# Four decoder layers in one kernel: overlapped transposes at the attentions' ends, and layer 4's keys and values worked out inside layer 3

## The chip, the core and the metric

The kernel runs on one core of a Trainium2 chip as one program. A core has a matrix engine (TensorE, PE in the profile; PEld is its weight load), a vector engine (VectorE, DVE), an engine for functions of one input (ScalarE, ACT), a general one (GpSimd, POOL) and a queue engine that only issues transfers (SyncE, SP). Each engine runs its own list of instructions in order, and semaphores order them against each other. The metric is the device time of one execution in microseconds (us). For the kernel before, three runs gave 942.36, 943.34 and 943.76 us.

## What is computed

x is 4 batches of 512 tokens of 128 numbers, the context 4 x 77 rows of 96. Four layers follow each other, and each is a cross attention and a mixture of 8 experts, both added to x:

```python
x = x + xattn_0(layernorm(x), ctx)   # 16 heads of 64
x = x + ffn_0(layernorm(x))          # 8 experts, all of them dense, top 2, and a shared one
x = x + xattn_1(layernorm(x), ctx)   # 8 heads of 128
x = x + ffn_1(layernorm(x))          # top 2 of 8, tokens gathered by expert
x = x + xattn_2(layernorm(x), ctx, mask)  # 16 heads, one null key, LayerNorm of the output
x = x + ffn_2(layernorm(x))          # top 2 of 8, dense
x = x + xattn_3(layernorm(x), ctx)   # 16 heads of 8, with biases
x = x + ffn_3(layernorm(x))          # top 2 of 8, tokens gathered by expert

def xattn(x, y):                     # q, k, v by heads
    q, k, v = x @ wq, y @ wk, y @ wv
    attn = softmax(q @ k.T * scale)
    return (attn @ v) @ wo
```

The keys and values depend on the context alone, not on x. The kernel uses this: it folds the weights together ahead of the tokens, queries' weights into the keys (tile G) and output weights into the values (tile VW).

## The kernel before

The code counts layers as l = 0 to 3; the text says layer 1 to 4. The tokens are 16 tiles of 128 (T = 16, TPB = 4 tiles in a batch). Nothing is scheduled by a tool: each engine's list is written by hand in a block of its own, and for each layer has the functions `attention`, `front` (LayerNorm of x into RW, its transposes into XTA, and the router's products, "gates"), `router`, and the experts.

**Attention.** A tile is one or two units (`HALVES`: 1 unit in layer 2, 2 in the others) of 8 x 77 scores. For each unit TensorE makes the scores in PSUM (L683, in layer 4 L677), VectorE takes the largest and subtracts it (L1669, L1680, L1676), ScalarE takes the exponential (L1169), VectorE sums it (L1686), GpSimd normalises (L1415), TensorE turns the probabilities into PSUM (`transpose_p`: L692, four chunks in bank 4, L697, the fifth in bank 5), ScalarE copies them to SBUF (`p_out`: PT, L1155 and L1157), and TensorE multiplies with VW (`project`, L714). VectorE adds the result to x (L1703) and takes statistics (`stats`, L1653). In layer 3 the output has a LayerNorm of its own: ScalarE squares it (`o_square`), GpSimd takes the power (`o_pow`), VectorE scales it (L1707) and GpSimd adds it to x (`o_add`, L1427). Transposes run two tiles behind the scores (three in layer 2), so at the end of an attention 4 units (3 in layer 2) are left with transposes and projections alone:

```python
for t in range(T - lag, T):
    for hf in range(H):
        transpose_p(t, t % GROUP[l], hf, lambda: pe.wait_ge(xtb_ready, t0 + T))
        for j in keys_between(l, t, hf):
            keys(l + 1, j)
        project(t, t % GROUP[l], hf)
```

PSUM and PT hold one turned unit, so a unit's projection waits for the copy of its own transposes. The products for the next layer's keys (L560, 8 chunks of 308 columns; 1 chunk for layer 4) stand between the two.

**The end of an attention on VectorE.** Variances of the first 12 tiles (8 small operations; GpSimd takes the power, L1360), then the normalised rows RW of 12 tiles (L1649 x12), then the last tiles' additions and statistics, the variances of the last 4 tiles, and RW of those. TensorE turns RW (L786), ScalarE copies XTA (L1222, L1224), TensorE makes the gates (L773), and the router's chain of small operations runs on VectorE. Where TensorE would sit idle the code has products without use, `fill(n, bank)` (L547).

**From layer 3 to layer 4.** After its router, layer 3 has its dense experts (`experts2`, L918 to L934, in a loop). GpSimd splits the transposed input into two halves (XAL, L1482) after `front`; after the router's end it scales weights, makes layer 4's key blocks (G, L1387) and value blocks (`blocks3`, L1399): the 128 value rows times a mask of 8 heads, for 4 batches x 2 halves. The tile for them, VB3, has room for two, so that the third waits until TensorE has used the first. After the experts TensorE runs `project_values(3)`: 8 units of 5 products (L634) and a bias row (L637), each copied to VW by ScalarE (L1125, L1130). Only then does ScalarE load its table for Exp and normalise the first tile (L1138), and TensorE turn it (L655). LayerNorm of layer 4 is one part of 16 tiles (`PARTS[6]`), behind the value blocks on GpSimd.

## Time and profile before

| | |
|---|---|
| three runs | 942.36, 943.34, 943.76 us |
| the profiled execution | 940.32 us, span 938.5 us |
| busy: PE, PEld, DVE, ACT, POOL | 88%, 69%, 62%, 43%, 45% of the span |
| layer 1: attention, then front, router and experts | from 41.2, from 142.3 us |
| layer 2: the same | from about 250, from 328.9 us |
| layer 3: the same | from 472.5, from 580.6 us |
| layer 4: the same | from 668.7, from 770.5 us |

The profiled execution is 1.8 us longer than its span. Busy time says which engine has much work; it does not say what the time waits for. For this the chain of waits is read, which goes back from the last instruction to what released each one. The stages follow each other on x, so that the stretches between attention and experts, where one engine waits for the next, are as much part of the time as the stretches in which TensorE is busy throughout.

### The profile page before, as it was taken

The numbers are of one execution on the slowest core, as the hardware profiler recorded it, in microseconds if no ns is written. First come the engines' busy times: TensorE is split into PE (matmuls) and PEld (weight loads), VectorE is DVE, ScalarE is ACT, GpSimd is POOL, SyncE is SP. The second block draws the span as 40 slices with busy tenths as digits, with TensorE's granted clock in tenths as the row PEclk, the third lists the DMA queues.
The fourth block names the chain that finished last, engine by engine and source line by source line (L and its number), as shares of the span: only waits on it lengthen the run. The fifth ranks groups of instructions, "written<-read, shape, count | busy, mean of one in ns | idle before, by whom it ended". The sixth has DMA issues, their size and how long they took to land.

```text
span 938.5 us, 15863 instructions
## 1 busy us (share of the span) xinstructions
PE 828.4 (88%) x5155; PEld 645.6 (69%) x5155; DVE 577.9 (62%) x1348; ACT 407.3 (43%) x943; POOL 421.6 (45%) x400
## 2 busy tenths in 40 slices
PE   8999999999879867899799997899899984799990
PEld 4778886888757643456757776578577762499990
DVE  2298885455548865222399996444489877355544
ACT  6655556222255514334646654322466640234430
POOL 1444444355313517636545565400444440667751
PEclk9999999999999985999999999999999996799996
DMA  9800000766040001134500000000200023321115
GB/s 312 281 1 0 0 1 3 273 216 233 1 168 1 1 1 44 51 97 142 163 20 0 0 1 1 1 1 0 102 1 1 1 44 103 38 33 30 45 35 146
DMA packets 35659, 60.81 MB, mean 65 GB/s; under 512 B 4194, under 2 KB 25220, under 8 KB 33554
## 3 DMA queue, kind: packets, MB, share of 16 engines
q1 hardware_dynamic: 30994, 52.03, 16.7%
q0 software_dynamic: 4608, 8.02, 3.7%
q8 instruction: 35, 0.57, 0.2%
q14 instruction: 22, 0.18, 0.1%
HBM read 46.12 MB, written 15.38 MB: 66 GB/s over the span
## 4 chain that ended last, share of the span: by engine, by line
PE 55%; issue 13%; DVE 13%; POOL 9%; ACT 6%; DMA 4%; POOLq 0%; DVEq 0%; SPq 0%; ACTq 0%
PE PS L714 8%; PE PS L999 5%; PE PS L683 4%; PE PS L634 3%; POOL slots L1531 3%; PE PS L862 3%; PE PS L692 3%; POOL PR L1415 3%; PE PS L547 2%; PE PS L982 2%; PE PS L934 2%; PE PS L983 2%; PE PS L984 2%; DVE X L2077 2%; PE PS L988 2%
## 5 line engine op out<-in xcount | busy, mean ns | idle before, releaser
L1415 POOL TENSOR_TENSOR PR<-PR,RI 128x616 f32<-128x616 f32 (+1 forms) x112 | 136.8, 1222 | 198.8 <-DVE RI L1697 198.8
L714 PE MATMUL PS<-VW,PT 128*128 128x128 f32 (+5 forms) x1120 | 151.4, 282 | 16.9 <-ACT PT L1155 8.2
L714 PEld LDWEIGHTS PS<-VW,PT 128*128 128x128 f32 (+2 forms) x1120 | 133.8, 191 | 38.1 <-issue 12.1
L1155 ACT ACTIVATE PT<-PS 128x512 f32<-128x512 f32 x112 | 66.8, 596 | 125.0 <-PE PS L697 125.0
L1669 DVE TENSOR_REDUCE MX<-PS 128x8 f32<-128x616 f32 (+1 forms) x112 | 88.8, 793 | 47.5 <-PE PS L683 39.7
L683 PE MATMUL PS<-G,XTB 128*128 (+3 forms) x320 | 100.8, 438 | 1.5 <-DVE PR L1680 1.4
L2055 DVE TENSOR_TENSOR HS<-PS,GS 128x384 f32<-128x384 f32 (+2 forms) x80 | 42.4, 530 | 86.7 <-ACT GS L1296 86.5
L1686 DVE TENSOR_REDUCE RS<-PR 128x8 f32<-128x616 f32 (+1 forms) x112 | 88.7, 792 | 10.0 <-ACT PR L1169 6.3
L1169 ACT ACTIVATE PR<-PR 128x616 f32<-128x616 f32 (+1 forms) x112 | 81.1, 724 | 29.7 <-DVE PR L1680 23.3
L683 PEld LDWEIGHTS PS<-G,XTB 128*128 128x128 f32 x320 | 56.0, 195 | 42.8 <-issue 41.4
L547 PE MATMUL PS<-FILL 128*128 128x512 bf16 x227 | 63.9, 429 | 8.7 <-DVE X L2077 4.4
L1296 ACT ACTIVATE GS<-PS 128x384 f32<-128x384 f32 (+2 forms) x80 | 37.5, 469 | 76.0 <-PE PS L984 52.5
L692 PE MATMUL PS<-CN,PR 128*128 128x128 f32 x448 | 67.5, 273 | 1.2 <-POOL PR L1415 1.2
L1680 DVE TENSOR_TENSOR PR<-PS,MX 128x616 f32<-128x616 f32 (+1 forms) x80 | 63.5, 793 | 0.1
L1456 POOL TENSOR_TENSOR PR<-PR,GS 128x512 f32<-128x512 f32 x32 | 40.9, 1279 | 49.0 <-ACT GS L1252 49.0
L1497 POOL DMA_INDIRECT XS<-slots,GID x40 | 42.1, 1053 | 38.6 <-DVE SID L1828 26.8
L634 PE MATMUL PS<-AW,VB 128*128 128x128 f32 (+2 forms) x432 | 53.6, 279 | 4.3 <-ACT VB L1107 2.6
L634 PEld LDWEIGHTS PS<-AW,VB 128*128 128x128 f32 (+2 forms) x432 | 49.6, 189 | 7.5 <-ACT VB L1107 3.2
L692 PEld LDWEIGHTS PS<-CN,PR 128*128 128x128 f32 x448 | 52.8, 141 | 2.3 <-POOL PR L1415 1.7
L1514 POOL DMA_INDIRECT made<-YS,SID x40 | 42.0, 1049 | 24.3 <-ACT YS L1307 14.5
L1360 POOL TENSOR_TENSOR SM<-SM,NH 128x12 f32<-128x12 f32 (+2 forms) x13 | 25.3, 1947 | 60.3 <-DVE SM L1619 30.6
L547 PEld LDWEIGHTS PS<-FILL 128*128 128x128 bf16 x227 | 24.3, 113 | 36.4 <-issue 16.9
(266 smaller groups left out, 1760.1 us busy)
## 6 DMA issues: line engine op xcount, KB each, us to landing
VW<-slots SPq DMA_DIRECT2D x8, 1024.0 KB, 6.4
made<-XS SPq DMA_DIRECT2D x2, 2048.0 KB, 20.2
AW<-in_aw SPq DMA_DIRECT2D x2, 2048.0 KB, 8.4
AW<-slots SPq DMA_DIRECT2D x4, 1024.0 KB, 5.1
RW<-made SPq DMA_DIRECT2D x16, 256.0 KB, 4.8
WS<-in_ew SPq DMA_DIRECT2D x8, 384.0 KB, 3.3
WK<-in_ew SPq DMA_DIRECT2D x3, 768.0 KB, 5.8
WG<-in_ew SPq DMA_DIRECT2D x3, 768.0 KB, 10.8
```

Of the source, the lines that this page charges most:

```text
L547: mm(PS[:, bank, :], FILL[:, 0:P], FILL[:, :], start=True, stop=True)
L634: op = mm(acc, lhs, AW[:, w0 + j * P:w0 + (j + 1) * P], start=(n == 0), stop=(n == len(ws) - 1 and not bias))
L683: op = mm(flat[:, a:z], lhs[:, par, :], g[:, a:z], start=True, stop=True)
L692: mm(PS[:, 4, c * P:(c + 1) * P], src[:, c * P:(c + 1) * P], ident, is_transpose=True, start=True, stop=True)
L714: op = mm(acc, PT[0:m, c, :], VW[0:m, batch_of(t), hf * 5 + c, :], start=(hf == 0 and c == 0), stop=end)
L999: op = mm(PS[:, 4 + (k * G + g) % 2, j * P:(j + 1) * P], HS[:, q, j * P:(j + 1) * P], w_down[:, (2 * H + c) * P:(2 * H + c + 1) * P], star ...
L1155: A(PT[:, 0:4, :], PS[:, 4, :].rearrange("p (c n) -> p c n", n=P), ACT.Copy).then_inc(pte_ready, 1)
L1169: A(p, p, ACT.Exp).then_inc(exp_ready, 1)
L1415: g.tensor_tensor(p, p, RI[:, q, :].unsqueeze(2).to_broadcast([P, 8, KEYS[l]]), ALU.mult).then_inc(prob_ready, 1)
L1669: v.tensor_reduce(mx, scored(q), AX.X, ALU.max).then_inc(max_ready, 1)
L1680: v.tensor_tensor(prview(l, ph * H + hf), scored(q), MX[:, q, :].unsqueeze(2).to_broadcast([P, 8, KEYS[l]]), ALU.subtract).then_inc(sub_re ...
L1686: v.tensor_reduce(RS[:, q, :], prview(l, ph * H + hf), AX.X, ALU.add).then_inc(sum_ready, 1)
```

## The change

At an attention's end each unit's transposes go ahead of the projection of the unit before (`turn_last`), into banks 4 and 5 or 2 and 3 in turn, and PT has two sides. Keys of layers 2 and 3 are no longer made between those units, but half of them ahead of batch 0 and half ahead of batch 1 in `front`; the fills ahead of batch 3 go (in layer 4, fills stand ahead of batches 0 and 1). VectorE makes RW of 4 tiles ahead of the last tile's update (8 ahead of the last two tiles' in layer 3), and the rest after the last variances. Layer 4's keys and value rows are made in tile 1 of layer 3's attention, its value blocks there (5 of 8) and after the split of the input (3), in a tile BL3 that holds all eight; its products are made ahead of batch 2 in layer 3's `front` (3 units) and ahead of the router's sums (5 units, in place of 16 fills). LayerNorm of layer 4 has two parts, the first inside the experts, whose loop on VectorE is written out.

```diff
-PARTS = [[(0, TPB), (TPB, T)] if stage == 4 else [(0, T)] if stage % 2 == 0 else [(0, T - TPB), (T - TPB, T)] for stage in range(8)]
+PARTS = [[(0, TPB), (TPB, T)] if stage == 4 else [(0, T // 2), (T // 2, T)] if stage == 6 else [(0, T)] if stage % 2 == 0 else [(0, T - TPB), (T - TPB, T)] for stage in range(8)]
...
+                    sp.wait_ge(gk_done, B)
...
-        def keys_between(l, t, hf):
-            if l == 3:
+        def keys_in_front(l, b):
+            if l >= 2 or b > 1:
                 return []
-            n, i = LAG[l] * HALVES[l], (t - (T - LAG[l])) * HALVES[l] + hf
-            return range(i * CHUNKS[l + 1] // n, (i + 1) * CHUNKS[l + 1] // n)
+            n = CHUNKS[l + 1]
+            return range(b * (n // 2), n // 2) if b == 0 and n > 1 else range(n // 2, n) if b == 1 else []
...
+            def value_rows3():
+                mm(PS[:, 4, 0:B * NK], AW[0:CD, P:2 * P], CT[:, :], start=True, stop=True).then_inc(p_mm, 1)
+            def project_values(l, first=0, units=None):
...
                 if l == 3:
-                    pe.wait_ge(e_mul, SLOT0[3])
+                    pe.wait_ge(upd_done, 3 * T)
...
-                                lhs = VB[:, j, col:col + m] if l < 3 else VB3[:, col:col + m]
+                                lhs = VB[:, j, col:col + m] if l < 3 else BL3[:, u * 8 * NK + P * c:u * 8 * NK + P * c + m]
...
                 if l == 3:
                     pe.wait_ge(gk_done, B)
+                    pe.wait_ge(e_mul, SLOT0[3])
+                    pe.wait_ge(e_acc, DOWN2 + B)
...
+                    if l == 2 and isinstance(t, int) and t == 1:
+                        keys(3, 0)
+                        value_rows3()
+                    if l == 2 and isinstance(t, int) and t == lag:
+                        pe.wait_ge(p_ev, values_made(3))
...
-                for t in range(T - lag, T):
-                    for hf in range(H):
-                        transpose_p(t, t % GROUP[l], hf, lambda: pe.wait_ge(xtb_ready, t0 + T))
-                        for j in keys_between(l, t, hf):
-                            keys(l + 1, j)
-                        project(t, t % GROUP[l], hf)
+                units = [(t, hf) for t in range(T - lag, T) for hf in range(H)]
+                def turn_last(i):
+                    t, hf = units[i]
+                    u, bank_ = t * H + hf, 4 - 2 * (i % 2)
+                    pe.wait_ge(prob_ready, u0 + u + 1)
+                    if i % 2 == 0:
+                        pe.wait_ge(xtb_ready, t0 + T)
+                    if i == 1:
+                        pe.wait_ge(sub_ready, u0 + T * H)
+                    else:
+                        pe.wait_ge(pte_last, u0 + u - (1 if i else 0))
+                    src = PR[:, (t % GROUP[l]) * H + hf, :]
+                    for c in range(4):
+                        mm(PS[:, bank_, c * P:(c + 1) * P], src[:, c * P:(c + 1) * P], ident, is_transpose=True,
+                           start=True, stop=True)
+                    m = rows_of(l, 4)
+                    mm(PS[0:m, bank_ + 1, 0:P], src[:, 4 * P:4 * P + m], ident, is_transpose=True,
+                       start=True, stop=True).then_inc(pt_ready, 1)
+                turn_last(0)
+                for i, (t, hf) in enumerate(units):
+                    if i + 1 < len(units):
+                        turn_last(i + 1)
+                    project(t, t % GROUP[l], hf, i % 2)
...
-                    if b == B - 1:
-                        fill({0: 6, 1: 7, 2: 11, 3: 3}[l], 2)
+                    for j in keys_in_front(l, b):
+                        keys(l + 1, j)
+                    if l == 3 and b < 2:
+                        fill((4, 6)[b], 2)
+                    if l == 2 and b == 2:
+                        project_values(3, 0, 3)
...
                 if l == 2:
-                    fill(16, 2)
...
-                    pe.wait_ge(p_ev, values_made(3))
+                    pe.wait_ge(p_ev, PREP0[4])
...
+                if l == 2:
+                    project_values(3, 3)
+                if l < 2:
...
-                def p_out(t, hf):
+                def p_out(t, hf, side):
                     act.wait_ge(pt_ready, u0 + t * H + hf + 1)
-                    A(PT[:, 0:4, :], PS[:, 4, :].rearrange("p (c n) -> p c n", n=P), ACT.Copy).then_inc(pte_ready, 1)
+                    bank_ = 4 - 2 * side
+                    A(PT[:, side, 0:4, :], PS[:, bank_, :].rearrange("p (c n) -> p c n", n=P), ACT.Copy).then_inc(pte_ready, 1)
                     m = rows_of(l, 4)
-                    A(PT[0:m, 4, :], PS[0:m, 5, 0:P], ACT.Copy).then_inc(pte_last, 1)
+                    A(PT[0:m, side, 4, :], PS[0:m, bank_ + 1, 0:P], ACT.Copy).then_inc(pte_last, 1)
...
+                        if l == 2 and hf == 0 and isinstance(t, int) and t == 1:
+                            keys(3, 0)
+                            value_rows3()
+                        if l == 3 and hf == 0 and isinstance(t, int) and t == 3:
+                            act.wait_ge(shift_ready, shifts_before(l) + 2)
...
+            def block3(u):
+                pool.wait_ge(p_mm, PREP0[3])
                 pool.wait_ge(p_ev, values_made(3))
...
+                w, b, hf = 8 * NK, u // 2, u % 2
+                g.tensor_tensor(BL3[:, u * w:(u + 1) * w].rearrange("p (h k) -> p h k", k=NK),
+                                KV[:, 1, b * NK:(b + 1) * NK].unsqueeze(1).to_broadcast([P, 8, NK]),
+                                headmask[:, 8 * hf:8 * hf + 8].unsqueeze(2).to_broadcast([P, 8, NK]), ALU.mult).then_inc(vb_ready, 1)
...
                     for hf in range(H):
+                        if l == 2 and last(t) and hf == H - 1:
+                            o_pow(T - lag - 1, (T - lag - 1) % 2)
                         normalise(t, ph, hf)
+                        if l == 2 and isinstance(t, int) and 3 <= 2 * t + hf < 8:
+                            block3(2 * t + hf - 3)
...
                     o_add(T - lag - 2, (T - lag - 2) % 2)
+                    o_add(T - lag - 1, (T - lag - 1) % 2)
...
+                if l >= 2:
+                    powers(2 * l, 1)
...
+                    for u in range(5, 2 * B):
+                        block3(u)
...
-                    blocks3()
...
+                if l == 2:
+                    begin_update(T - lag - 1, (T - lag - 1) % 2)
                 variances(2 * l + 1, 0)
                 if l == 2:
                     end_update(T - lag - 2, 0)
-                for t in range(T - lag - 1, T):
+                if l != 2:
+                    begin_update(T - lag - 1, (T - lag - 1) % 2)
+                end_update(T - lag - 1, (T - lag - 1) % 2)
+                if l == 2:
+                    front(l, 0, 2 * TPB)
+                for t in range(T - lag, T):
+                    if l != 2 and t == T - 1:
+                        front(l, 0, TPB)
                     begin_update(t, t % 2)
                     end_update(t, t % 2)
-                    if t == T - lag - 1:
-                        front(l, 0)
+                variances(2 * l + 1, 1)
+                front(l, 2 * TPB if l == 2 else TPB, T - TPB)
+                front(l, T - TPB, T)
...
-                with dve.Fori(0, B // 2) as r:
+                for r in range(B // 2):
                     for m in range(2 * N):
                         gated(2 * r, m)
                         if m == N:
                             outputs(2 * r, 0)
+                        if r and m == 1:
+                            variances(6, 0)
+                        if r and m == 3:
+                            shifts(3, 0)
```

**TensorE from the end of layer 2's attention to the gates.** CN,PR are the transposes of the probabilities, VW,PT the projections, CTM,AW the keys of layer 3, CN,RW the transposes of the rows, FB,XTA the gates. Before:

```order
L697 MATMUL PS<-CN,PR 104x128
L560 MATMUL PS<-CTM,AW 128x308 x3
L714 MATMUL PS<-VW,PT 128x128 x5
L692 MATMUL PS<-CN,PR 128x128 x4
L697 MATMUL PS<-CN,PR 104x128
L560 MATMUL PS<-CTM,AW 128x308 x3
L714 MATMUL PS<-VW,PT 128x128 x5
L786 MATMUL PS<-CN,RW 128x128 x8
L773 MATMUL PS<-FB,XTA 128x8 x4
L786 MATMUL PS<-CN,RW 128x128 x4
L773 MATMUL PS<-FB,XTA 128x8 x4
L547 MATMUL PS<-FILL 128x512 x7
```

and now:

```order
L785 MATMUL PS<-CN,PR 128x128 x4
L788 MATMUL PS<-CN,PR 104x128
L720 MATMUL PS<-VW,PT 128x128 x5
L785 MATMUL PS<-CN,PR 128x128 x4
L788 MATMUL PS<-CN,PR 104x128
L720 MATMUL PS<-VW,PT 128x128 x10
L563 MATMUL PS<-CTM,AW 128x308 x4
L821 MATMUL PS<-CN,RW 128x128 x4
L563 MATMUL PS<-CTM,AW 128x308 x4
L821 MATMUL PS<-CN,RW 128x128 x4
L804 MATMUL PS<-FB,XTA 128x8 x4
L821 MATMUL PS<-CN,RW 128x128 x4
```

The keys have left the units and stand around the first transposes of rows, and a unit's transposes stand ahead of the projection of the one before. The 7 fills are gone.

**TensorE from layer 3's gates (FA,XTA) to the router's sums (RT,CN).** AW,BL are the products of layer 4's value blocks. Before:

```order
L786 MATMUL PS<-CN,RW 128x128 x8
L773 MATMUL PS<-FA,XTA 128x8 x4
L786 MATMUL PS<-CN,RW 128x128 x4
L773 MATMUL PS<-FA,XTA 128x8 x4
L547 MATMUL PS<-FILL 128x512 x11
L786 MATMUL PS<-CN,RW 128x128 x4
L773 MATMUL PS<-FA,XTA 128x8 x4
L547 MATMUL PS<-FILL 128x512 x2
L773 MATMUL PS<-FA,XTA 128x8 x4
L599 MATMUL PS<-CT,AW 128x308
L547 MATMUL PS<-FILL 128x512 x16
L813 MATMUL PS<-RT,CN 128x256
```

and now, from the second gates on:

```order
L804 MATMUL PS<-FA,XTA 128x8 x4
L821 MATMUL PS<-CN,RW 128x128 x4
L804 MATMUL PS<-FA,XTA 128x8 x4
L549 MATMUL PS<-FILL 128x512 x2
L804 MATMUL PS<-FA,XTA 128x8 x4
L638 MATMUL PS<-AW,BL 128x128 x4
...
L638 MATMUL PS<-AW,BL 104x128
L638 MATMUL PS<-AW,BL 128x128 x4
L638 MATMUL PS<-AW,BL 104x128
L847 MATMUL PS<-RT,CN 128x256
L854 MATMUL PS<-CN,RT 8x128 x16
```

Five units of value products stand where the 16 fills stood, and three more ahead of these rows. Nothing of them is left behind the experts.

**VectorE at the end of layer 4's attention.** X<-X,PS adds a tile's output, ST<-X is its statistics, SM the variances, RW the normalised rows. Before:

```order
L1703 TENSOR_TENSOR X<-X,PS 128x128
L1653 BN_STATS ST<-X 128x6
L1649 TENSOR_SCALAR RW<-X,SM 128x128 x12
L1703 TENSOR_TENSOR X<-X,PS 128x128
L1653 BN_STATS ST<-X 128x6
L1703 TENSOR_TENSOR X<-X,PS 128x128
L1653 BN_STATS ST<-X 128x6
L1599 TENSOR_TENSOR SM<-ST 128x4 x3
...
L1623 SCALAR_TENSOR_TENSOR SM<-SM 128x4
L1649 TENSOR_SCALAR RW<-X,SM 128x128 x4
L1602 TENSOR_SCALAR RT<-PS 128x128
```

and now:

```order
L1756 TENSOR_TENSOR X<-X,PS 128x128
L1706 BN_STATS ST<-X 128x6
L1756 TENSOR_TENSOR X<-X,PS 128x128
L1706 BN_STATS ST<-X 128x6
L1702 TENSOR_SCALAR RW<-X,SM 128x128 x4
L1756 TENSOR_TENSOR X<-X,PS 128x128
L1706 BN_STATS ST<-X 128x6
L1652 TENSOR_TENSOR SM<-ST 128x4 x3
...
L1676 SCALAR_TENSOR_TENSOR SM<-SM 128x4
L1702 TENSOR_SCALAR RW<-X,SM 128x128 x12
L1655 TENSOR_SCALAR RT<-PS 128x128
```

Of the 12 rows ahead of the last two tiles' updates, 4 are left ahead of the last one, and 8 have moved behind the last variances.

## Rows read from the trace of the kernel before

**Rows 1.** The page: the chain that ended last, shares of the span by engine.

```profile
PE 55%; issue 13%; DVE 13%; POOL 9%; ACT 6%; DMA 4%; POOLq 0%; DVEq 0%; SPq 0%; ACTq 0%
```

**Rows 2.** The chain of waits, layer 3's experts to layer 4's attention: start us, us, what.

```profile
655.04 1.23 POOL VB L1399
...
666.73 1.28 ACT L1061
...
668.66 0.34 PE PS L655
```

**Rows 3.** Timeline, same stretch: start us, us, engine line op out<-in [idle before <-releaser].

```profile
650.71 0.60 ACT L1271 ACTIVATE GS<-PS 128x512 f32<-128x512 f32 x1 [1.69 <-PE PS L920]
...
653.42 0.69 DVE L2009 TENSOR_TENSOR X<-X,PS 128x512 f32 x1 [1.39 <-PE PS L934]
...
657.15 2.27 PE L634 MATMUL PS<-AW,VB 128*128 128x128 f32 x18
...
672.31 0.80 DVE L1669 TENSOR_REDUCE MX<-PS 128x8 f32<-128x616 f32 x1 [5.06 <-PE PS L677]
```

**Rows 4.** The chain of waits at the end of layer 4's attention.

```profile
761.37 1.35 PE PS L714 x10
762.73 0.44 PE PS L692 x4
763.31 0.61 ACT PT L1155
...
769.25 1.40 PE PS L714 x10
```

**Rows 5.** Timeline from the end of layer 4's attention to its last rows RW.

```profile
766.81 3.16 DVE L1649 TENSOR_SCALAR RW<-X,SM 128x128 f32<-128x128 f32 x12 [1.86 <-POOL SM L1360]
...
773.17 1.01 POOL L1360 TENSOR_TENSOR SM<-SM,NH 128x4 f32<-128x4 f32 x1 [6.40 <-DVE SM L1623]
...
774.21 1.12 DVE L1649 TENSOR_SCALAR RW<-X,SM 128x128 f32<-128x128 f32 x4 [1.12 <-POOL SM L1360]
```

**Rows 6.** Timeline at the end of layer 2's attention.

```profile
323.96 3.16 DVE L1649 TENSOR_SCALAR RW<-X,SM 128x128 f32<-128x128 f32 x12 [1.86 <-POOL SM L1360]
...
327.70 1.38 PE L714 MATMUL PS<-VW,PT 128*128 128x128 f32 x10 [1.66 <-DVE ST L1653]
...
332.66 1.12 DVE L1649 TENSOR_SCALAR RW<-X,SM 128x128 f32<-128x128 f32 x4 [1.12 <-POOL SM L1360]
...
335.60 0.95 PE L773 MATMUL PS<-FB,XTA 128*128 128x8 f32 x8
```

**Rows 7.** Timeline at the end of layer 1's attention: two keys, and the last gates.

```profile
137.40 1.20 PE L560 MATMUL PS<-CT,AW 96*128 96x308 f32 x4
...
148.78 0.95 PE L773 MATMUL PS<-FA,XTA 128*128 128x8 f32 x8
```

**Rows 8.** Timeline at the end of layer 3's attention: the last update, and the last gates.

```profile
582.70 0.46 POOL L1427 TENSOR_TENSOR X<-X,OT 128x128 f32<-128x128 f32 x1 [0.52 <-DVE OT L1707]
...
589.13 0.95 PE L773 MATMUL PS<-FA,XTA 128*128 128x8 f32 x8
```

**Rows 9.** Timeline, GpSimd and VectorE in layer 1's router.

```profile
151.16 5.09 POOL L1452 TENSOR_TENSOR XAL<-XTA,HI 128x512 fp32r<-128x512 f32 x4
...
153.88 1.24 DVE L1758 SCALAR_TENSOR_TENSOR RT<-RT,CN 128x128 f32<-128x128 f32 x1
...
157.41 0.29 DVE L1758 SCALAR_TENSOR_TENSOR RT<-RT,CN 128x128 f32<-128x128 f32 x1
```

**Rows 10.** Timeline, TensorE at the router's sums of layer 3.

```profile
597.64 0.70 PE L813 MATMUL PS<-RT,CN 128*128 128x256 f32 x2 [3.49 <-DVE RT L1884]
```

**Rows 11.** Busy us by stretch: PE, PEld, DVE, ACT, POOL, then PEclk, DMA share, GB/s.

```profile
597.60:601.00 3.40, 3.36 (x19) 2.40 (x20) 1.27 (x6) 0.00 (x0) 1.10 (x2) 0.70 0.00 0
684.00:728.00 44.00, 43.47 (x322) 33.41 (x319) 39.27 (x78) 27.99 (x72) 19.46 (x16) 1.00 0.01 1
```

**Rows 12.** Timeline, ScalarE at the start of layer 3's attention.

```profile
481.40 0.72 ACT L1169 ACTIVATE PR<-PR 128x624 f32<-128x624 f32 x1 [1.04 <-DVE PR L1680]
```

80 lines of the change are left out of this document (36 added, 44 removed).

## The prediction

> **What bounds the kernel now.** I first read the chain that ended last, by engine [rows 1]: TensorE holds 55% of the span, but 13% are issue, 13% VectorE, 9% GpSimd and 6% ScalarE. So the time is mostly TensorE in the attentions and experts, and a good quarter lies in stretches where one engine hands on to the next. The change works on those alone, so the next views are the chain and the timelines of the stretches that it touches.
>
> The largest is between layer 3's experts and layer 4's attention. VectorE makes the experts' last addition to x from 653.42 to 654.11 [rows 3], yet the first transpose of layer 4 begins at 668.66, and the chain between them runs through GpSimd's value blocks, 1.23 us each, and then ScalarE's table [rows 2]. The value products stand there too, 18 passes in 2.27 us, 0.126 each [rows 3]. None of this depends on x.
>
> The second kind is the end of an attention. In layer 4 three units take 769.25 − 761.37 = 7.88 us, 2.63 each, and the chain goes projection, transposes, copy, projection [rows 4]. VectorE has 12 normalised rows (3.16 us) in front of the last updates [rows 5, 6]. The last rows RW come behind a power on GpSimd (1.01) [rows 5].
>
> **The change part by part.** Every sum is against the profiled execution, 940.32 us, which is 3.0 us below the median of the runs, 943.34.
>
> *The join of layers 3 and 4.* Blocks, products and copies go from here. Next in line is ScalarE: its last expert activation ends at 650.71 + 0.60 = 651.31 [rows 3], the table takes 1.28 [rows 2], and a normalised row some 0.5 behind that, so about 653.3. TensorE now waits for the last addition to x, 654.11, so its first transpose stands at about 654.15 in place of 668.66: 14.5 us less. What could be late next is VectorE. It must do its statistics and the small variance operations of the second half (about 3 us behind 654.1, to 657.1) before it takes the first maximum. That came 672.31 − 668.66 = 3.65 after the transpose [rows 2, 3], so it is due at 657.8, 0.7 us later than VectorE is free. Bounds: −15.2, if the attention's first tile also runs smoother, and −11, if the variances stretch by their waits for GpSimd.
>
> *End of layer 4's attention.* The units' pace was 2.63, since each projection waited for the copy of its own transposes. Now that copy lies beside the projection before. From the first projection's start at 761.37 TensorE has four of them, 1.35 each, and between them the transposes of two units, 0.44 [rows 4] and some 0.1 for the fifth chunk: 761.37 + 5.4 + 1.1 = 767.9, in place of 769.25 + 1.40 = 770.65. VectorE makes 4 rows from 766.81, when the power is there, to 767.9, the last update and statistics to 768.5 and the small variance operations (1.8: before, 2.5 from the last projection's end at 770.65 to GpSimd's start at 773.17, less 0.7 for addition and statistics) to 770.3. The power runs beside the next 8 rows (8 × 0.263 = 2.1, from 3.16 / 12 [rows 5]), to 772.4, and the last 4 end at 773.55. Before, they ended at 774.21 + 1.12 = 775.33 [rows 5]. So −1.8, of which TensorE, which now has more gates close behind each other, gives 0.3 back: −1.5 (−1.8 to −0.5).
>
> *End of layer 2's attention.* The third projection waited 1.66 for VectorE, which was in its 12 rows, and ended at 329.08; the last rows RW began 3.58 later [rows 6]. Now VectorE makes 4 rows from 323.96 to 325.0, and its last update follows. Statistics end at 325.6, variances at 327.45, 8 rows at 329.6 and the last 4 at 330.7, against 333.78. The 8 keys have to go somewhere. They stand before and between the transposes of rows: 8 × 0.60 = 4.8 us, from two in 1.20 [rows 7]. Projections end near 323.8, so keys and transposes fill TensorE to about 329.6, which is just when the rows come. The last gates ended 2.77 behind the last rows (336.55 − 333.78 [rows 6]), so they end at about 333.7: −2.8 (−3.3 to −1.5).
>
> *End of layer 1's attention.* Here there are two units per tile, eight keys also, and TensorE is the tighter one: 4.8 us of keys and four times 1.25 of transposes and gates behind the last projection. I place the last gates at 149.0 to 149.5 against 149.73 [rows 7]: −0.5 (−1.5 to +0.7).
>
> *Start of layer 3's attention.* The key and value rows add two products and two copies of 0.52, which fit in ScalarE's idle 1.04 [rows 12]. The five blocks, 1.23 each as in [rows 2], fill GpSimd's gaps between normalisations, and some push the next by a little: +0.5. Bounds: 0, if every gap holds one, and 5 × 1.23 = 6.1, if every one is on the path.
>
> *End of layer 3's attention and router.* The last update was at 582.70 [rows 8] behind 12 rows; it should come 1.6 earlier, 581.1. But three units of products wait for exactly this update in front of batch 2: 36 passes of 0.126 [rows 3], 4.5 us, where 11 fills stood. Two transposes and three gates follow, and the last gates end at 589.9 against 590.08 [rows 8]: −0.2 (−2.1 to +0.7). Then three blocks on GpSimd (3.7 us) run beside VectorE's chain of the router. The nearest rows are layer 1's: beside 5.09 us of GpSimd's additions a VectorE operation took 1.24 instead of 0.29 [rows 9]. I take three operations with about 0.7 lost each, +2.0 (0 to +2.9, three times the full 0.95). On the other side the fills ended 3.49 us ahead of the router's sums [rows 10], and in the next 3.40 us, with 3.36 of TensorE, the granted clock was 0.70, between the two levels of 1.2 and 2.4 GHz [rows 11]. The five product units fill that idle time. With a full clock 3.36 × 0.30 = 1.0 is saved (0 to −1.0). Together +0.8 (−3.1 to +3.6).
>
> On the port the Trainium skill has a rule (SBUF — State Buffer, "Who interferes with whom"): VectorE and GpSimd share one pair of ports as an exclusive lock, so an operation of VectorE that needs it waits for GpSimd's whole instruction. [Rows 9] agree in size: 1.24 is about one operation of GpSimd (5.09 / 4). By the rule each of the three blocks would hold VectorE once, and the term would be at its upper end, +2.9.
>
> Sum: −14.5 −1.5 −2.8 −0.5 +0.5 +0.8 = −18.0. The profiled execution becomes 922.3 and the median, 3.0 above it, **925.3 us**. The forecast's own range is 921 to 929.
>
> **The rivals.**
>
> *Ends give nothing.* TensorE has the same products at the ends as before, only in another place; if it has no idle time left there, the terms of layers 1, 2 and 4 (4.8 together) vanish and only the join pays. For it speaks that 8 keys in a row fill layer 2's front almost exactly. Against it speaks the wait of 1.66 for VectorE in [rows 6], which the keys cannot hide. 925.3 + 4.8 = 930.1.
>
> *Blocks on the path at layer 3's start.* The softmax there goes VectorE, ScalarE, GpSimd, TensorE, and a block ahead of a normalisation delays it by up to 1.23. All five: 6.1 instead of 0.5, 930.9. Against it: transposes run two tiles behind, so that one late normalisation has slack.
>
> *Ports.* Three VectorE operations held for a whole block each: 2.9 in place of 2.0, 926.2. For it [rows 9]; against it, that only some of the chain's operations have two inputs in SBUF.
>
> *Slower: the clock in layer 4's attention.* TensorE was idle 3.49 ahead of the 0.70 of [rows 10, 11]. The change takes fills away at the start of layer 4's attention, and if TensorE stayed at the lower level (1.2 GHz), its work there would double. In the 44 us of [rows 11] 16 half-tiles took 43.47 of TensorE, 2.72 each, so each would cost 2.7 more. From the seventh half-tile on (18.0 / 2.7 = 6.7) the gain is gone; four tiles (8) give 925.3 + 21.6 = 946.9. Against it: TensorE's busy share is 99% once the attention runs, with the clock at 1.00 [rows 11].
>
> That the change doesn't do what it says can't be for the join, since no product with VW stands there any more; it can be for the ends, and that is the first rival.
>
> **How the numbers follow.** Forecast 0.62; ends give nothing 0.16; blocks on the path 0.08; ports 0.09; slower 0.03; within 0.2% 0.02. Less than 0.2% (1.9 us) can't be told from no change for this kernel. The first four are all faster by over that: 0.95. The range has to take in 930.1 and 930.9 with a little of what lies above them, and below, the join at −15.2, the router at −3.1 and layer 2 at −3.3, not all together: 919 to 932.5.
>
> **What would show it.** *Join*: the first transpose of layer 4 within 1 us behind the experts' last addition, no value products between the two, the first maximum some 3.7 later; if the gap is over 3 us, a wait that I have not named took its place. *Ends*: projections 1.9 us apart or less; in layer 2 the third no longer behind VectorE's rows; distance from the last projection to the last gates. If TensorE has no idle time from the last projection to the last gates, the first rival holds. *Start of layer 3*: idle time of TensorE in the first three tiles as before. *Router of layer 3*: two-input operations of VectorE at about 1 us beside the three blocks, and the granted clock at 1.0 in the sums. *Wrong altogether*: a stretch that I have not named, above all the middle of an attention, whose time changes by more than 1 us.

## The result, and the profile after

The changed kernel takes 934.28 us, the median of 20 runs (929.50 to 940.97), against 944.13 for the kernel before, also 20 runs (939.62 to 948.90). The ratio is 0.9896, 95% interval 0.9878 to 0.9914. The forecast was 925.3, range 919.0 to 932.5. The sign was right and the size was not: about 10 us came where 18 were forecast, and the time lies above the range.

The profiled executions are nearer to each other than the medians: 940.32 and 934.75 us, spans 938.5 and 932.8. The one of before lies 3.8 below its median of 20, the one of after at its own. What follows compares these two, stretch by stretch, between events that both have: first and last maximum that VectorE takes in an attention, last gates, first sums of a router, first transpose of layer 4, and the last instruction. "Clock lost" is worked out from the granted clock: each microsecond counts one minus its clock, so that 2 us at the lower of the two levels (0.50) lose 1. In the last row most of it lies in layer 2's and layer 4's experts and at the very end, in both kernels nearly alike.

| stretch (us) | before | after | difference | forecast | clock lost, before / after |
|---|---|---|---|---|---|
| layer 1, last maximum to last gates | 19.55 | 19.41 | −0.14 | −0.5 | 0 / 0 |
| layer 2, the same | 20.81 | 19.14 | −1.67 | −2.8 | 0 / 0 |
| layer 3, first to last maximum | 89.44 | 92.42 | +2.98 | +0.5 | 0 / 0 |
| layer 3, last maximum to last gates | 23.22 | 25.88 | +2.66 | −0.2 | 0 / 5.1 |
| layer 3, last gates to router's sums | 7.56 | 9.65 | +2.09 | +2.0 | 0 / 0 |
| router's sums to layer 4's first transpose | 71.02 | 55.74 | −15.28 | −14.5, −1.0 | 1.7 / 0 |
| layer 4, that transpose to last maximum | 89.93 | 92.61 | +2.68 | 0 | 0 / 3.4 |
| layer 4, last maximum to last gates | 19.48 | 21.18 | +1.70 | −1.5 | 0 / 3.4 |
| all the rest | 597.48 | 596.78 | −0.70 | 0 | 43.5 / 43.8 |

The sum is −5.68 against −18.0. The join is as forecast. The timeline of after, at the end of layer 3's experts (start us, us, engine line op out<-in, and in brackets the idle time before with what ended it):

```profile
656.74 1.28 ACT L1097 ACT_TABLE_LOAD   x1
...
657.50 1.16 PE L968 MATMUL PS<-FA,HS 128*128 128x128 f32 x8 [0.52 <-DVE HS L2065]
...
658.70 0.69 DVE L2072 TENSOR_TENSOR X<-X,PS 128x512 f32<-128x512 f32 x1 [1.25 <-PE PS L968]
659.74 0.30 PE L661 MATMUL PS<-CN,XN 128*128 128x128 f32 x1 [1.08 <-DVE X L2072]
```

Between the last addition to x, which ends at 659.39, and the transpose lie 0.35 us. Before, they lay 14.55 apart [rows 2, 3]. But TensorE is idle 1.08 here, and behind that gap the next view, busy time by stretch (start, end and length, the busy time of PE, PEld, DVE, ACT and POOL, then the granted clock PEclk, the third number from the end, the share of the DMA engines and GB/s), shows something that the forecast gave a chance of 3 in 100 in another form:

```profile
579.40:588.60 9.20, 9.20 (x40) 8.38 (x40) 5.51 (x24) 3.32 (x8) 3.91 (x6) 0.50 0.01 2
588.60:594.40 5.80, 5.73 (x47) 5.31 (x48) 0.01 (x1) 3.10 (x8) 2.48 (x2) 0.94 0.00 0
661.00:668.00 7.00, 5.86 (x16) 2.38 (x18) 2.43 (x8) 2.04 (x5) 1.64 (x1) 0.52 0.00 0
766.90:776.00 9.10, 8.87 (x38) 7.08 (x38) 2.39 (x9) 1.55 (x2) 0.00 (x0) 0.50 1.02 284
```

Three stretches run at the lower level of 1.2 GHz, one at the end of layer 3's attention, one at the start and one at the end of layer 4's; the last goes on behind the gates, and with that loses 5.1 us of clock in all. In each TensorE waits where the change left it less work: 2.28 us, 1.08 us (above), and 1.23 us ahead of layer 4's second batch of rows. The length of a gap alone doesn't decide it: at the end of layer 3's attention the kernel before has one of 2.55 us ahead of a projection and loses nothing there:

```profile
576.74 1.38 PE L714 MATMUL PS<-VW,PT 128*128 128x128 f32 x10 [2.55 <-DVE OT L1707]
```

The first of the three low stretches in the timeline of TensorE of the changed kernel:

```profile
579.36 0.87 PE L821 MATMUL PS<-CN,RW 128*128 128x128 f32 x3 [2.28 <-DVE RW L1702]
...
584.29 4.63 PE L638 MATMUL PS<-AW,BL 128*128 128x128 f32 x20
...
592.15 0.96 PE L804 MATMUL PS<-FA,XTA 128*128 128x8 f32 x8
```

The last projection ends at 577.08, 3.7 us earlier than before, and TensorE waits 2.28 for the first rows RW. Then 20 passes of the value products take 4.63 us, 0.23 each, where [rows 3] had 0.126. The forecast had put just these products on the path, at the full clock.

### The profile page after: what moved, and what is told of

Same layout as the page of the kernel before. It is cut to its first block, busy times and chain, and to the rows that moved or that the text cites. A ratio compares the mean times of both kernels' runs of the same rounds, so it can differ in the third digit from the quotient of the medians.

```text
span 932.8 us, 15712 instructions
## 1 busy us (share of the span) xinstructions
PE 826.2 (89%) x5100; PEld 648.6 (70%) x5116; DVE 578.1 (62%) x1357; ACT 408.1 (44%) x943; POOL 421.7 (45%) x401
## 4 chain that ended last, share of the span: by engine, by line
PE 55%; DVE 13%; issue 12%; POOL 9%; ACT 6%; DMA 3%; POOLq 0%; DVEq 0%; ACTq 0%; SPq 0%
PE PS L720 7%; PE PS L1033 5%; PE PS L689 4%; PE PS L638 3%; POOL PR L1462 3%; POOL slots L1583 3%; PE PS L896 3%; PE PS L698 2%; DVE X L2144 2%; PE PS L968 2%; PE PS L1016 2%; PE PS L1017 2%; PE PS L1018 2%; PE PS L804 2%; PE PS L549 2%
## 5 line engine op out<-in xcount | busy, mean ns | idle before, releaser
L1722 DVE TENSOR_REDUCE MX<-PS 128x8 f32<-128x616 f32 (+1 forms) x112 | 88.8, 793 | 47.1 <-PE PS L689 40.3
L1410 POOL TENSOR_TENSOR SM<-SM,NH 128x12 f32<-128x12 f32 (+3 forms) x14 | 25.8, 1843 | 99.6 <-DVE SM L1672 76.7
L549 PE MATMUL PS<-FILL 128*128 128x512 bf16 x176 | 54.8, 460 | 10.0 <-DVE X L2144 4.6
L698 PE MATMUL PS<-CN,PR 128*128 128x128 f32 x388 | 58.5, 272 | 1.3 <-POOL PR L1462 1.2
L1566 POOL DMA_INDIRECT made<-YS,SID x40 | 42.0, 1050 | 24.0 <-ACT YS L1355 14.3
L698 PEld LDWEIGHTS PS<-CN,PR 128*128 128x128 f32 x388 | 45.7, 141 | 2.3 <-POOL PR L1462 1.7
L1583 POOL DMA_INDIRECT slots<-RW,IX x32 | 34.2, 1067 | 26.8 <-issue 26.8
L638 PE MATMUL PS<-AW,VB 128*128 128x128 f32 (+2 forms) x352 | 42.7, 278 | 3.6 <-ACT VB L1147 2.6
L1016 PE MATMUL PS<-H 128*128 128x256 f32 (+1 forms) x128 | 44.5, 348 | 1.0 <-DVE XSL L2114 1.0
```

What stands on the lines that cost most here:

```text
L549: mm(PS[:, bank, :], FILL[:, 0:P], FILL[:, :], start=True, stop=True)
L638: op = mm(acc, lhs, AW[:, w0 + j * P:w0 + (j + 1) * P], start=(n == 0), stop=(n == len(ws) - 1 and not bias))
L698: mm(PS[:, 4, c * P:(c + 1) * P], src[:, c * P:(c + 1) * P], ident, is_transpose=True, start=True, stop=True)
L1016: mm(acc, WH3[:, k, w:w + P], XH3[:, k, cols], start=True, stop=False)
L1722: v.tensor_reduce(mx, scored(q), AX.X, ALU.max).then_inc(max_ready, 1)
```

## The experiments

All are the changed kernel with one edit. Stretches are compared with the table's column of after.

**Fills in layer 3's front.**

```diff
+                    if l == 2 and b == 0:
+                        fill(10, 2)
                     if l == 2 and b == 2:
+                        fill(5, 2)
                         project_values(3, 0, 3)
```

> The changed kernel, with 10 products without use ahead of the first transposes of rows at the end of layer 3's attention and 5 ahead of the three units of value products. In the changed kernel TensorE is idle 2.28 us there and the granted clock is at 0.50 until about 588.6, so that a pass of the value products takes 0.25 us in place of 0.126. Clock theory: with the idle time filled the clock stays at 1.00, the last gates of layer 3 end 3.5 to 5 us earlier (about 590 in place of 594.35) and the whole kernel is 3 to 5 us faster than the changed one. Rival (the three units are on the path whatever the clock, and the fills only add work): last gates within 1 us of 594.35 or later, no gain.

From last maximum to last gates it took 22.93 us, 2.95 less, with no clock lost; that is 0.29 less than before, where the forecast had 0.2 less. The two later kernels with these fills lose nothing there either (22.94 and 22.92 us). The changed kernel and the nine others without them all lose 3.4 to 6.2 us of clock in this stretch. Its windows:

```profile
577.20:583.00 5.80, 5.36 (x31) 2.96 (x30) 3.14 (x12) 2.48 (x6) 3.26 (x7) 1.00 0.00 0
583.00:591.60 8.60, 8.53 (x69) 7.97 (x71) 3.74 (x18) 4.36 (x10) 4.84 (x5) 1.00 0.00 0
602.00:606.00 4.00, 4.00 (x20) 2.86 (x18) 1.14 (x6) 1.31 (x1) 2.35 (x6) 0.57 0.00 0
660.00:674.00 14.00, 12.95 (x35) 4.99 (x36) 6.44 (x12) 3.98 (x9) 3.41 (x3) 0.51 0.00 1
```

The stretch was cured, and the kernel was not faster: 935.23 us (4 runs). The last two rows show where the gain went in the profiled execution. The clock now falls in the router, where it had not, and at the start of layer 4's attention it is low for twice as long (6.8 lost instead of 3.4), though no instruction there differs. The transpose-to-last-maximum stretch took 96.03 us, 3.4 more than after. So the clock theory holds for the stretch, if with 2.95 us instead of 3.5 to 5, and its second half, that the kernel would be 3 to 5 us faster, does not.

**Fills ahead of layer 4.**

```diff
                 if l == 3:
+                    fill(5, 2)
                     pe.wait_ge(gk_done, B)
```

> The changed kernel, with 5 products without use between layer 3's experts and the first transpose of layer 4, where TensorE is idle 1.08 us; behind that gap the granted clock is 0.62 and 0.50 until 667.5. Clock theory: this gap makes the clock fall; with it filled the second maximum of layer 4 comes 3.5 us or less behind the first again (in the changed kernel 3.55 against 1.91 before) and the kernel gains 1.5 to 3 us. Rival (the short waits of 0.4 us between the first transposes and queries suffice, with the fills only the kernel before's larger filling would help): clock as in the changed kernel, change under 0.5 us.

From the first transpose to the last maximum it took 89.92 us, 2.69 less, and as long as before; the clock is 1.00:

```profile
657.50:661.00 3.50, 2.93 (x21) 2.13 (x20) 1.50 (x3) 2.85 (x5) 0.00 (x0) 1.00 0.00 0
661.00:668.00 7.00, 5.55 (x26) 2.43 (x25) 5.14 (x16) 2.52 (x7) 1.64 (x1) 1.00 0.00 0
765.00:774.00 9.00, 5.65 (x43) 4.36 (x43) 4.95 (x19) 1.96 (x4) 0.00 (x0) 1.00 1.00 306
```

In this execution the end of layer 4's attention kept its clock as well, though nothing was done there: 18.0 us from last maximum to last gates, 1.5 less than before, as forecast. The kernel took 932.44 us (4 runs, 928.56 to 934.29), which can't be told from the changed one. Nor do the fills always hold the clock: the three later kernels that have them each lose 1.7 us of it in this attention, which takes 91.5 us there.

**Fills at the end of layer 4.**

```diff
-                        fill((4, 6)[b], 2)
+                        fill((4, 12)[b], 2)
```

> The changed kernel, with 12 in place of 6 products without use ahead of batch 1 in layer 4's front; TensorE is idle 1.23 us behind the 6, and from about 767 on the granted clock is 0.50. Clock theory: the clock stays at 1.00 until the last gates, which end 2 to 4 us earlier relative to the last projection (12.3 us in the changed kernel, 7.4 before). Rival (the lower clock comes from other, smaller gaps, or from the load of the transfers that begin there): clock at 0.50 from 767 as in the changed kernel, no gain.

From last projection to last gates it took 9.08 us, not 12.26, clock 1.00. By itself this proves little, as the run before this one, without these fills, gave 9.08. Of all kernels with the new order here, six of the ten without the 12 fills lost clock at this place (11.2 to 12.5 us) and four did not (9.08); the two with them did not. The whole: 934.13 us (4 runs), the same as the changed kernel.

**Eight more fills ahead of layer 3.**

```diff
-                fill({2: 12}.get(l, 0), 7)
+                fill({2: 20}.get(l, 0), 7)
```

> The changed kernel with 20 in place of 12 products without use ahead of layer 3's attention, nothing else: all that follows stands about 1.8 us later. The end of layer 4's attention took 12.3 us from last projection to last gates with the clock at 0.50 in three kernels and 9.07 with the clock at 1.00 in three others that have the same instructions there. Theory (whether the clock falls in a gap depends on when the gap comes, not on the instructions there alone): at least one of layer 3's end (17.27, 5.1 us of clock lost), layer 4's start (3.4 lost) and layer 4's end (5.1 lost) changes its loss by 1.7 us or more. Rival (each gap has its price): all three lose what they lose in the changed kernel.

One execution, 941.22 us. The edit doesn't do what it was made for. VectorE, and not TensorE, sets the first maximum of layer 3: it comes 0.83 us later than in the changed kernel, and 0.86 of delay was there at the last gates of layer 2 already, ahead of the edit. The attention itself takes 0.40 more. Behind it all the stretches hold the same instructions as in the changed kernel, and the losses changed:

```profile
579.00:596.00 17.00, 14.79 (x95) 13.73 (x96) 7.62 (x30) 7.03 (x16) 8.56 (x12) 0.80 0.00 1
604.00:612.00 8.00, 7.45 (x33) 5.28 (x35) 2.24 (x9) 2.49 (x3) 4.32 (x8) 0.79 0.00 0
663.00:681.00 18.00, 16.94 (x49) 6.91 (x51) 8.75 (x17) 4.12 (x10) 5.28 (x4) 0.53 0.01 1
773.00:785.00 12.00, 10.02 (x41) 7.32 (x39) 4.75 (x19) 1.77 (x3) 0.00 (x0) 0.57 0.85 246
```

Clock lost: 3.4 at layer 3's end (5.1 in the changed kernel), 1.7 behind the router's sums (0), 8.5 at layer 4's start (3.4), 5.1 at its end (5.1, both with what follows the gates). Layer 1's end, ahead of the edit, lost 1.05 where the changed kernel lost nothing, so the edit can't be named as the cause of these differences. The start of layer 4 alone went from 92.61 to 97.64 us.

What the run does show is that a gap has no fixed price. The traces of nine kernels that have the same instructions at layer 4's start, without fills there, bear it out: six lose 3.4 us of clock, and the others 1.7, 6.8 and 8.5. In the six the clock falls 0.3 to 1.2 us behind the first transpose, in those that lose 6.8 and 8.5 it falls 2.4 and 2.8 us behind it, and in the one that loses 1.7, 3.3 behind it. So the loss goes with when the fall comes after the gap. It doesn't go with the place in the kernel: two of these first transposes stand at 661.02 and 661.07 us, and lose 8.5 and 1.7.

The 20 runs of the changed kernel vary in the same way without any edit. For each, span times one minus mean clock is the clock lost. It runs from 48.2 to 61.0 us, and the span follows it with a correlation of 0.96, 0.84 us for each us lost. So most of the spread of this kernel, 929.5 to 941.0, goes with the clock. The kernel before lost 43.1 to 55.7 us in 31 runs, with a correlation of 0.81 and 0.47 us for each us.

**One block per tile.**

```diff
-PEEL = [2, 1, 2, 2]
+PEEL = [2, 1, 3, 2]
...
-                        if l == 2 and isinstance(t, int) and 3 <= 2 * t + hf < 8:
-                            block3(2 * t + hf - 3)
+                        if l == 2 and isinstance(t, int) and hf == 0 and 1 <= t < 6:
+                            block3(t - 1)
```

> The changed kernel, with the five value blocks of layer 3's attention one per tile, behind the first normalisation of tiles 1 to 5, in place of two per tile in tiles 1 to 3 (five tiles instead of four are written out ahead of the loop). In the changed kernel units 5 to 10 of this attention lose 3.0 us against before. Theory: the loss comes from a block ahead of the power of the output's LayerNorm; behind the first normalisation GpSimd has 1.4 us free, and the loss goes to under 0.8 us, the kernel gains 2 to 3 us. Rival (every block costs some 0.6 us wherever it stands, through VectorE's shared port or the delay of the next normalisation): the loss stays at about 3.0 us.

89.41 us from first to last maximum, 3.0 less than after, and as before. In the changed kernel GpSimd and the engines behind it looked like this, from 494.62 on:

```profile
494.62 1.22 POOL L1446 TENSOR_TENSOR BL<-KV,CN 128x616 f32<-128x616 f32 x1
495.79 0.19 POOL L1467 TENSOR_TENSOR OE<-OV,EPS 128x1 f32<-128x1 f32 x1
496.06 0.56 POOL L1469 TENSOR_TENSOR OR<-OE,NH 128x1 f32<-128x1 f32 x1
496.71 0.35 DVE L1760 SCALAR_TENSOR_TENSOR OT<-PS,OR,CN 128x128 f32<-128x128 f32 x1 [1.26 <-issue]
497.25 1.43 PE L720 MATMUL PS<-VW,PT 128*128 x10 [1.95 <-DVE OT L1760]
```

The block stands ahead of `o_pow`, VectorE is idle 1.26 for its result, and TensorE 1.95 for VectorE's. With one block per tile, behind the first normalisation:

```profile
499.31 1.22 POOL L1446 TENSOR_TENSOR BL<-KV,CN 128x616 f32<-128x616 f32 x1
500.87 1.23 POOL L1462 TENSOR_TENSOR PR<-PR,RI 128x624 f32<-128x624 f32 x1 [0.34 <-DVE RI L1750]
502.06 0.19 POOL L1467 TENSOR_TENSOR OE<-OV,EPS 128x1 f32<-128x1 f32 x1
```

GpSimd still idles 0.34 behind the block, so that the block doesn't delay the normalisation behind it. The kernel took 932.71 us (4 runs, 930.68 to 937.37). This edit also writes out two tiles more, which the run of ten tiles below prices.

**All eight blocks there.** One per tile in tiles 1 to 8, `PEEL` 5, no block beside the router, and the 5 fills of the second run.

```diff
-                    for u in range(5, 2 * B):
-                        block3(u)
```

> The changed kernel with all eight value blocks in layer 3's attention, one per tile behind the first normalisation (tiles 1 to 8), none beside the router, and 5 products without use ahead of layer 4's first transpose. Theory: attention of layer 3 without the loss of 3.0 us; in the router of layer 3, 9.65 us from last gates to sums, the 2.1 us of held VectorE operations go (7.6); in all 4 to 7 us faster than the changed kernel, some 928 to 930. Rival (blocks cost 0.6 each wherever they are): attention 1.5 to 5 us longer than with five well placed ones.

88.00 us from first to last maximum, 1.4 less than before, and 7.95 from last gates to the router's sums, 1.70 less than after. VectorE's operations in the router of the changed kernel, and then of this one:

```profile
595.65 3.64 POOL L1446 TENSOR_TENSOR BL<-KV,CN 128x616 f32<-128x616 f32 x3
...
597.12 1.09 DVE L1652 TENSOR_TENSOR RT<-RT,SM 128x128 f32<-128x128 f32 x1
598.25 1.19 DVE L1821 SCALAR_TENSOR_TENSOR RT<-RT,CN 128x128 f32<-128x128 f32 x1
```

```profile
590.73 0.29 DVE L1651 TENSOR_TENSOR RT<-RT,SM 128x128 f32<-128x128 f32 x1
591.05 0.29 DVE L1820 SCALAR_TENSOR_TENSOR RT<-RT,CN 128x128 f32<-128x128 f32 x1
```

0.80 and 0.90 went with the blocks, as the forecast's port term had it. A third operation, the first TENSOR_SCALAR, took 0.43 before and 0.73 in both of these kernels, so that one was held by the split of the input and not by a block. The median is 923.81 us (922.14, 922.91, 924.71 and 938.27), ratio to before 0.9789, interval 0.9738 to 0.9840, which doesn't meet the changed kernel's. It is more than the 4 to 7 us over the changed kernel that were expected; the ten tiles written out, which the expectation left out, are one part of that.

**Ten tiles written out.** Only `PEEL = [2, 1, 5, 2]`, the blocks where the change has them.

> The changed kernel with ten tiles of layer 3's attention written out ahead of the loop in place of four, the blocks as in the changed kernel. With eight blocks placed over ten written-out tiles this attention took 88.0 us from its first to its last maximum, less than the 89.4 of before. Theory (a turn of the loop costs, so writing out gains 1.4): here 92.4 less 1.4, 91.0. Rival (writing out gives nothing, and a block's other place gave it): 92.4.

90.41 us, 2.0 less than after: a little over the theory's 1.4. Maxima of tiles in the loop stood 6.13 us apart; over the six tiles newly written out (units 56 to 68) it was 35.6 in place of 37.9. What in a turn of the loop costs this is not shown. One execution, 928.82 us. So of the 3.0 us of one block per tile about 0.7 may be this, by its two tiles (a third of 2.0). With ten tiles written out in both kernels, the five blocks of the change took 90.41 us and the eight, one per tile, 88.00: these 2.4 us go with the place of the blocks.

**The old ends.** Layers 1, 2 and 4 as before: old order, keys between, 12 rows early, old fills.

```diff
+                if l != 2:
+                    for t, hf in units:
+                        transpose_p(t, t % GROUP[l], hf, lambda: pe.wait_ge(xtb_ready, t0 + T))
+                        for j in keys_between(l, t, hf):
+                            keys(l + 1, j)
+                        project(t, t % GROUP[l], hf, 0)
+                    return
...
+                else:
+                    front(l, 0, T - TPB)
```

> The changed kernel with the ends of the attentions of layers 1, 2 and 4 as before: one turned unit at a time, keys between transposes and projection, 12 rows RW ahead of the last tiles, and the fills before the last batch. Layer 3's end and the join stay changed. Theory (the new ends gain a little, unless TensorE's clock falls behind them): from the last maximum to the last gates 19.5 to 19.6, 20.8 and 19.5 us in layers 1, 2 and 4, as before, against 19.4, 19.1 and 21.2 in the changed kernel, of which layer 4 has 5.1 us of lost clock; in all the kernel within 1 us of the changed one. Rival (the new ends pay by 4.8 us as forecast): 3 us or more slower than the changed one.

19.55, 20.81 and 19.48 us, as before, in all three without lost clock. The whole: 935.49 us (5 runs, 933.48 to 942.65), 1.2 above the changed kernel's median, within the spread of both, though it lost less clock (median 50.4 us against 53.1). The new ends give 0.14, 1.67 and, where the clock holds, 1.49 us; where it falls at layer 4's end, they cost 1.70 there.

**All products in the router.**

```diff
-                    if l == 2 and b == 2:
-                        project_values(3, 0, 3)
...
-                if l == 2:
-                    project_values(3, 3)
+                if l == 2:
+                    project_values(3)
```

> The changed kernel with all 8 units of layer 4's value products ahead of the router's sums of layer 3, in place of 3 in its front and 5 in the router. The 3 units take 4.6 us at the full and over 7 at the lower clock, ahead of the third batch. Theory (they are on the path where they stand): the last gates of layer 3 end 2 to 5 us earlier, the router then waits for the 8 units for 1 to 2 us; in all 1 to 3 us faster. Rival (the rows RW are the path there): last gates within 1 us of the changed kernel's distance to the last projection, 17.3 us, and the router 1 to 2 us longer.

A miss of the theory. Last projection to last gates took 16.14 us, only 1.13 less, with 8.5 us of clock lost from 579 to 596 (gates and the first products), and the router 13.47, 3.8 more, in which 2.3 of these 8.5 were lost. 937.86 us (9 runs), where 1 to 3 less than the changed kernel's 934.28 was expected. Its ratio to before, 0.9945 (0.9919 to 0.9971), lies above the changed kernel's interval, so it is slower. The router hides five units; how much of the 3.8 is the three more and how much the clock is open.

**Copies later.**

```diff
             def scatter(l):
+                pool.wait_ge(f_xn, T * l + T)
```

> The changed kernel, with GpSimd's four copies of the rows RW (layers 2 and 4, ahead of the scatter) waiting for all rows and not for each batch's. In the changed kernel the 12 late rows of layer 2 take 4.26 us beside these copies, against 3.16 without. Theory (shared port): they take 3.2, the last gates come 0.8 to 1.1 us earlier from the last projection in layer 2 (10.2 us). Rival (TensorE's keys set the end there): rows 3.2 us, but gates within 0.2 us of the same distance.

The 12 rows of layer 2 in the changed kernel, and in this one:

```profile
327.64 4.26 DVE L1702 TENSOR_SCALAR RW<-X,SM 128x128 f32<-128x128 f32 x12
```

```profile
326.01 3.16 DVE L1703 TENSOR_SCALAR RW<-X,SM 128x128 f32<-128x128 f32 x12
```

The rows are quicker by 1.1 us and the gates are not: 10.22 us from last projection in both. The rival holds, and TensorE's own list sets that end: 8 keys and then transposes and gates without a break. The median of 929.83 us (4 runs, 928.80 to 930.01) is lower, and so is the lost clock, 46.4 to 50.1 us; in the profiled execution none was lost at layer 4's end (9.08 us). Whether the edit has a part in that, as the copies of layer 4 move too, or whether it is one of the executions that lose little, is not shown.

**Together.** The eight blocks, the fills ahead of layer 4 and those of layer 3's front; and in the second kernel the 12 fills at layer 4's end too.

> All eight blocks in layer 3's attention and the 5 products ahead of layer 4's first transpose, as in the run before, and the 10 and 5 products without use in layer 3's front. Theory (each gap's price stands by itself): last gates of layer 3 at 14.3 us behind the last projection in place of 17.1, and 2 to 3 us faster than without them, some 921. Rival (TensorE's lost clock only moves to another gap, as with these fills in the changed kernel, where attention 4 and its join lost 4.7 us again): within 1.5 us of the kernel without them.

> The kernel of the same call's first run, and 12 in place of 6 products without use ahead of batch 1 in layer 4's front. Theory: end of layer 4 at 9.1 us from last projection to last gates, whatever happens ahead of it; as fast as the first or, in its disturbed executions, up to 3 us faster. Rival: the lower clock falls on that stretch as before (12.3 us) or on the start of the experts behind it.

922.89 us (6 runs, 921.55 to 931.56; ratio 0.9777, 0.9752 to 0.9803) and **919.96 us** (6 runs, 917.32 to 927.29; ratio 0.9760, 0.9724 to 0.9795). Both have 14.3 us from layer 3's last projection to its last gates. The first lost 5.1 us of clock at layer 4's end in its profiled execution (12.46 us), the second none there (9.08):

```profile
577.00:592.00 15.00, 14.48 (x105) 11.45 (x106) 7.09 (x29) 6.93 (x17) 8.71 (x12) 1.00 0.01 2
658.00:664.00 6.00, 5.63 (x20) 1.96 (x21) 3.38 (x5) 1.56 (x4) 1.14 (x1) 0.72 0.00 0
755.00:764.00 9.00, 8.87 (x65) 6.78 (x66) 6.01 (x27) 3.11 (x4) 1.04 (x1) 1.00 0.54 123
```

Both beat the kernel before and the changed one: the intervals of the ratio do not meet. What each set of fills gives in the median can't be told. The first lies 0.9 below the kernel with the eight blocks and without fills in layer 3 (923.81), where 2 to 3 were expected and the rival said under 1.5; the second lies 2.9 below the first, and the intervals of the three overlap. Layer 3's end gained 2.8 us in both (17.1 to 14.3). The profiled execution of the first lost clock elsewhere, 1.4 us at layer 1's end besides that of layer 4's.

## Why the prediction was wrong, point by point

*The join*: right. 15.28 us less from the router's sums to layer 4's first transpose, against 14.5 and 1.0 for the clock of the sums, which was 0.70 [rows 11] and is 1.00.

*The router's port*: right in size, +2.09 against +2.0, with some luck in the parts: two operations lost 0.80 and 0.90 to the blocks and a third 0.30 to the split, where three with 0.7 each were forecast, all to the blocks. The rule of the Trainium skill (SBUF — State Buffer, "Who interferes with whom") is that the two engines share ports under an exclusive lock. The forecast made 2.9 of it, by three blocks. The trace agrees on the mechanism, with 1.19 for an operation of 0.29, but for two blocks alone: beside the first of the three VectorE ran a RECIPROCAL at its usual 0.95.

*The clock*: the step that failed most. The forecast took the ends of layers 3 and 4 at the clock of before and filled one old gap, the router's, while the change left three places with little work: 2.28 us idle ahead of layer 3's first rows, 1.08 ahead of layer 4's first transpose, 1.23 ahead of its second batch of rows. It priced products by 0.126 a pass and they took 0.23. With the clock held by fills, or by chance, the three stretches measured −0.29, 0 and −1.49 against −0.2, 0 and −1.5; the lost clock adds 2.95, 2.69 and 3.19, in sum 8.8 us. The rival that named the clock had it for layer 4's start alone, and priced half-tiles of the whole attention; what came was a short stretch of 3.4 us of loss, 2.7 us of time. It is also the sign that the forecast had named for "wrong altogether": an attention without a term of its own whose time changed by more than 1 us.

*How much of the miss is the clock*: 8.8 is the figure of this pair of executions, in which the kernel before lost 45.2 us of clock and the changed one 55.7. In the medians of 31 and 20 runs it is 47.1 and 53.1, 6 more; at 0.84 us for each this is an estimate of 5 us. The median times moved by 9.85 instead of 18.0, so some 8 are missing, and 5 with the 2.5 and 1.1 of the next two points comes near to that.

*Blocks in layer 3's attention*: the term of +0.5 was mis-sized, +2.98. That GpSimd's gaps would hold the blocks was right for tiles 1 and 2 and wrong from the tile on that has an `o_pow` behind the block. The bound of 6.1 held it, and what the second rival named, blocks on the path, came in part.

*Layer 2's end*: −2.8 forecast, −1.67 measured. The forecast had the projections end near 323.8 and let the rows set the end, at 333.7. In the changed kernel:

```profile
322.34 2.50 PE L720 MATMUL PS<-VW,PT 128*128 128x128 f32 x20 [1.03 <-DVE ST L1706]
```

The last two projections wait 1.03 for VectorE, whose additions and statistics stand behind the small variance operations, and end at 324.84, 1.0 later than forecast. From there TensorE works without a gap through keys, transposes and gates, 10.22 us to 335.06, where the forecast's two numbers leave 9.9. So most of this miss is the wait in front of the projections, a step that the forecast did not have. The row time was not the path, as the later copies showed. TensorE without idle time from the last projection to the last gates was the forecast's sign that the ends give nothing; it came, and 1.67 us were gained all the same.

*Layer 1's end*: −0.14 in this execution, inside −1.5 to +0.7 and as argued, TensorE the tighter one. But the clock has a fourth place here. Of the twelve profiled kernels with the new order six lose 1.0 to 1.4 us of it before the last gates, and take 20.4 to 20.7 us; the two with the old order (19.55) lose none. In those six the new order costs 0.8 to 1.1 us instead of giving 0.14.

*Layer 4's end*: the mechanism as forecast. The last rows end earlier, and with the clock at 1.00 it gives 1.49, in all six profiled kernels that kept it.

The failing terms are 8.8 (clock), 2.5 (blocks) and 1.1 (layer 2's end), 12.4 in all, against a miss of 12.3 in the profiled pair. The fourth rival had 0.03 of the chances, and some of its mechanism came in every profiled kernel with the new join but one; the range had no room for it.

## What to carry to other kernels

When a change takes waiting, fills or filler work away around a matrix engine, list the gaps that the new order leaves on it, and take the work behind each gap at half the clock for one bound. Judge such edits by a stretch's time and its granted clock together and not by one profile, since the same list of instructions cost more in one execution than in another. And place side work on a helper engine by what stands right behind it in the queue (here the power of a LayerNorm), not by its idle share.

## What the runs showed of the hardware

TensorE's granted clock fell to 0.50 behind gaps of 1.08 to 2.28 us between products, more in some executions than in others for identical instructions, and at layer 4's end in six of ten kernels alone. A gap of 2.55 us in the kernel before and one of 1.03 in layer 2 of the changed kernel lost nothing. At one place, layer 4's start, the same instructions lost 1.7, 3.4, 6.8 or 8.5 us, and filling one gap was followed by a loss at another. The Trainium skill (TensorE: Matmul & The Clock Gate, Part 1) tells that the lower clock is the default and that activity releases it; the rows agree in that fills of bf16 products, 10 and 5 of them, held it at 1.00 at layer 3's end in all three kernels that have them. At layer 4's start 5 fills held it in one kernel of four, and the three others lost 1.7 us. What decides which gap counts these runs do not settle. Rows of VectorE beside GpSimd's copies took 4.26 us for 12 instead of 3.16. Six tiles more of written-out code ahead of a loop saved 2.0 us by themselves, in one execution.
